# A depthwise convolution moved from TensorE matmuls to ScalarE and VectorE, with a uniform schedule of slots

### What is the reference?

```python
zxbcdt = x @ W_in.T                                  # 1024 -> 4384 channels
z = zxbcdt[..., :D_INNER]                            # 2048 channels
xBC = zxbcdt[..., D_INNER:D_INNER + CONV_DIM]        # 2304 channels
dt = jax.nn.softplus(zxbcdt[..., D_INNER + CONV_DIM:] + dt_bias)
xBC = jnp.transpose(xBC, (0, 2, 1))
xBC = jax.lax.conv_general_dilated(xBC, conv_w[:, None, :], (1,), [(D_CONV - 1, 0)], feature_group_count=CONV_DIM)
xBC = jax.nn.silu(jnp.transpose(xBC + conv_b[None, :, None], (0, 2, 1)))
...
y = _rmsnorm(y * jax.nn.silu(z), norm_w)
```

### What does the change do?

The four taps leave TensorE. ScalarE reads the x unit's bank twice: once scaled by the last tap into an f32 accumulator `cacc`, once as it is into `raw`. VectorE adds the other three taps from `raw` with three instructions of 512 columns. ScalarE applies Silu and the bias, in place for B and C and into a bf16 tile `xc` for the rest. TensorE turns `xc` with four matmuls of 128 columns against the identity, into one of two banks, and ScalarE copies that to `xs_stage`. The banks of z groups and x units grow from two to four, dt has a bank of its own, the z ring grows from three to four tiles, and the `xs_stage` ring shrinks from four to three. The order is now 72 slots of one z group, one turn and one x unit. The diagonal matrices and the bias rows are no longer loaded, and the preparation of the bias rows during attention is gone. The casts of expert weights are spread otherwise: 160 in attention (112 before), none in the first projection (32 before), 32 in the first scan (40 before), 24 in the second projection (32 before). The scatters are issued in the first 32 slots.

```diff
-    IP, CV, YT, B1 = (pb[0], pb[1]), pb[2], pb[2], (pb[3], pb[4])
+    IP, CV, DT = (pb[0], pb[1], pb[3], pb[4]), (pb[2], pb[5]), pb[6]
...
+    def p_slot_pool(g, d, j):
+        if j % 16 == 0 and j < 48:
+            nb = j // 16 + 1
+            if nb >= 2:
+                g.wait_ge(s_ip, z_index(d, 16 * nb - 17) + 1)
+            g.dma_start(wzb[nb % 2][:], wz[d][nb]).then_inc(s_wz[nb % 2], 16)
+        if j % 8 == 1 and j < 64:
+            for t in (2 * (j // 8) + 2, 2 * (j // 8) + 3):
+                p_weights_pool(g, d, t)
+        if d == 0 and j < 32:
+            scatter_pool(g, j)
+        if d and j % 2 == 0 and j < 48:
+            cast_pool(g, 192 + j // 2, 193 + j // 2)
+        if j == 40:
             fold_start_pool(g, d)
...
-    def p_conv_pe(pe, d, n, dts):
...
-            pe.matmul(CV[:], sum3[:], bass.AP(cbr[t % 4], 0, [[128, 96], [0, 4], [1, 128]]),
-                      start=True, stop=False)
-            for kt in range(4):
-                for j in range(D_CONV):
-                    off = q * 512 + kt * 128 + (j if d == 0 else 3 - j)
-                    h = pe.matmul(CV[:, kt * 128:(kt + 1) * 128], raw[:, off:off + 128],
-                                  dg[:, j * 128:(j + 1) * 128],
-                                  start=False, stop=(kt == 3 and j == D_CONV - 1))
+    def p_turn_pe(pe, d, n):
+        e = d * NZ + n - 8
+        pe.wait_ge(s_sc, d * NX + n + 1)
+        if e >= 2:
+            pe.wait_ge(s_cev, e - 1)
+        for kt in range(4):
+            h = pe.matmul(CV[n % 2][:, kt * 128:(kt + 1) * 128],
+                          xc[n % 2][:, kt * 128:(kt + 1) * 128], id16[:],
+                          start=True, stop=True)
         h.then_inc(s_cv, 1)
...
+    def p_raw_act(a, d, n):
+        m, t, q = x_index(d, n), unit(n)[0], quarter(d, n)
         a.wait_ge(s_ip, m + 1)
         if n == 0:
             a.wait_ge(s_pad, d + 1)
+        if n >= 8:
+            a.wait_ge(s_cva, d * NX + n - 5)
         at = q * 512 + (3 if d == 0 else 0)
+        if d * NX + n >= 2:
+            a.wait_ge(s_sc, d * NX + n - 1)
+        a.activation(cacc[n % 2][:], IP[m % 4][:], AF.Identity,
+                     scale=convp[d][:, 5 * t + 3:5 * t + 4])
+        a.activation(rawb[t % 2][:, at:at + 512], IP[m % 4][:], AF.Identity).then_inc(s_ipf, 1)
+    def p_silu_act(a, d, n):
+        t, q = unit(n)[0], quarter(d, n)
+        a.wait_ge(s_cva, d * NX + n + 1)
+        if t < 2:
+            dst = BC[t][:, q * 512:(q + 1) * 512]
+        else:
+            dst = xc[n % 2][:]
+            if d * NZ + n - 8 >= 2:
+                a.wait_ge(s_cv, d * NZ + n - 9)
+        a.activation(dst, cacc[n % 2][:], AF.Silu,
+                     bias=convp[d][:, 5 * t + 4:5 * t + 5]).then_inc(s_sc, 1)
+    def p_conv_dve(v, d, n):
+        t, q = unit(n)[0], quarter(d, n)
+        v.wait_ge(s_ipf, x_index(d, n) + 1)
+        for j in range(D_CONV - 1):
+            off = q * 512 + (j if d == 0 else 3 - j)
+            src, w = rawb[t % 2][:, off:off + 512], convp[d][:, 5 * t + j:5 * t + j + 1]
+            if j:
+                v.drain()
+            h = v.scalar_tensor_tensor(cacc[n % 2][:], src, w, cacc[n % 2][:],
+                                       ALU.mult, ALU.add)
+        h.then_inc(s_cva, 1)
...
     def proj_pe(pe, d):
+        for j in range(NX + 3):
+            if j < NZ:
+                p_z_pe(pe, d, j)
+            if j - 3 >= 8:
+                p_turn_pe(pe, d, j - 3)
+            if j < NX:
+                p_x_pe(pe, d, j)
+            if j == 2:
                 p_dt_pe(pe, d)
+            if dt_step(j) >= 0:
+                p_dt_end_pe(pe, d, dt_step(j))
     def proj_act(a, d):
+        for j in range(NX + 3):
+            if 0 <= j - 2 < NX:
+                p_silu_act(a, d, j - 2)
+            if j < NZ:
+                p_z_act(a, d, j)
+            if j - 3 >= 8:
+                p_stage_act(a, d, j - 3)
+            if j < NX:
+                p_raw_act(a, d, j)
...
```

More of the change, by code:

```diff
@@ L84, in build_program @@
     wdt = [inp(f"wdt{d}", [128, NCH * NHEADS]) for d in range(2)]
-    convdiag = [inp(f"convdiag{d}", [NCONV_CH, 128, D_CONV * 128]) for d in range(2)]
-    convrow = [inp(f"convrow{d}", [1, D_INNER]) for d in range(2)]
-    convbc = [inp(f"convbc{d}", [128, 2]) for d in range(2)]
+    convpar = [inp(f"convpar{d}", [128, NCONV_CH * (D_CONV + 1)]) for d in range(2)]
     dpar = [inp(f"dpar{d}", [128, 3 * NHEADS]) for d in range(2)]
@@ L189, in build_program @@
     eye3_sb = top.tile("eye3_sb", [96, NHEADS], BF16)
-    sum3 = top.tile("sum3", [96, 128], BF16)
     dpar_sb = [top.tile(f"dpar_sb{d}", [128, 3 * NHEADS], F32) for d in range(2)]
-    convbc_sb = [top.tile(f"convbc_sb{d}", [128, 2], F32) for d in range(2)]
+    convp = [top.tile(f"convp{d}", [128, NCONV_CH * (D_CONV + 1)], F32) for d in range(2)]
     mnw = [top.tile(f"mnw{d}", [128, NINNER_CH], F32) for d in range(2)]
@@ L707, in build_program @@
     P_AT = B_AT + 32 * 1024
-    C_AT = P_AT + 29 * 1024
+    C_AT = P_AT + 28 * 1024
     xr = Region(B_AT, P_AT).tile("xn_rows_sb", [128, NTT * D], BF16)
     R = Region(C_AT, LIMIT - 448)
+    ones16 = R.tile("ones16", [128, 128], BF16)
     xmp = [R.tile(f"xm_pre{i}", [128, D], BF16) for i in range(2)]
@@ L954, in build_program @@
     wxb = [R.tile(f"wxb_{i}", [128, NCH * 128], BF16) for i in range(4)]
-    cdg = [R.tile(f"cdg_{i}", [128, D_CONV * 128], BF16) for i in range(4)]
-    cbr = [R.tile(f"cbr_{i}", [96, 128], BF16) for i in range(4)]
+    cacc = [R.tile(f"conv_acc{i}", [128, 512], F32) for i in range(2)]
     R = Region(C_AT, LIMIT)
@@ L970, in build_program @@
     rawb = [R.tile(f"raw_{i}", [128, T + 3], BF16) for i in range(2)]
-    stg = [R.tile(f"xs_stage_{i}", [128, 4 * 256], BF16) for i in range(4)]
+    stg = [R.tile(f"xs_stage_{i}", [128, 4 * 256], BF16) for i in range(3)]
+    xc = [R.tile(f"x_conv{i}", [128, 512], BF16) for i in range(2)]
+    zst.append(R.tile("zst_3", [128, 512], BF16))
     xws = [R.tile(f"xw_stage_{i}", [128, 4 * 256], BF16) for i in range(3)]
@@ L991, in build_program @@
     s_wx = [S(f"s_wx{i}") for i in range(4)]
-    s_cw = [S(f"s_cw{i}") for i in range(4)]
-    s_zst = [S(f"s_zst{i}") for i in range(3)]
+    s_zst = [S(f"s_zst{i}") for i in range(4)]
     s_xst, XST0 = x_ld, 64
@@ L1001, in build_program @@
         S("s_csp"), S("s_w"))
[L1003 to L1021, removed]
+    NX, NZ = 72, 64
@@ L1023, in p_start_pool, with z_index, x_index, unit @@
+    def z_index(d, j):
+        return d * (NX + NZ) + 2 * j
+    def x_index(d, j):
+        return d * (NX + NZ) + (2 * j + 1 if j < NZ else NZ + j)
+    def unit(n):
+        return 2 * (n // 8) + n % 2, n % 8 // 2
+    def quarter(d, n):
+        return unit(n)[1] if d == 0 else 3 - unit(n)[1]
     def p_start_pool(g, d):
-        g.dma_start(wzb[0][:], wz[d][0]).then_inc(s_wz[0], 16)
         for t in range(2):
             p_weights_pool(g, d, t)
+        g.dma_start(wzb[0][:], wz[d][0]).then_inc(s_wz[0], 16)
@@ L1040, in p_step_pool @@
-    def p_step_pool(g, d, k):
-        if k % 4 == 0 and k < 12:
-            nb = k // 4 + 1
+            g.wait_ge(s_ip, x_index(d, 8 * (t // 2) - 9) + 1)
+        g.dma_start(wxb[t % 4][:], wxbc[d][t]).then_inc(s_wx[t % 4], 16)
+    def p_slot_pool(g, d, j):
+        if j % 16 == 0 and j < 48:
+            nb = j // 16 + 1
             if nb >= 2:
-                g.wait_ge(s_ip, z_index(d, 4 * nb - 5, 3) + 1)
+                g.wait_ge(s_ip, z_index(d, 16 * nb - 17) + 1)
             g.dma_start(wzb[nb % 2][:], wz[d][nb]).then_inc(s_wz[nb % 2], 16)
-        for t in range(2, NCONV_CH):
-            if NU(k + 1) <= 8 * (t // 2) < NU(k + 2):
+        if j % 8 == 1 and j < 64:
+            for t in (2 * (j // 8) + 2, 2 * (j // 8) + 3):
@@ L1059, in wx_count, with p_z_pe @@
                    if u % 4 == t % 4 and (dd < d or u <= t))
[L1061 to L1069, removed]
+    def p_z_pe(pe, d, j):
+        m, nb, kt = z_index(d, j), j // 16, j % 16
+        if j % 16 == 0:
             pe.wait_ge(s_wz[nb % 2], 16 * (d * 2 + nb // 2 + 1))
-        if m >= 2:
-            pe.wait_ge(s_ipf, m - 1)
+        if m >= 4:
+            pe.wait_ge(s_ipf, m - 3)
         for c in range(NCH):
-            h = pe.matmul(IP[m % 2][:], xnb[c][:, kt * 128:(kt + 1) * 128],
+            h = pe.matmul(IP[m % 4][:], xnb[c][:, kt * 128:(kt + 1) * 128],
                           wzb[nb % 2][:, c * 512:(c + 1) * 512],
@@ new lines, in p_stage_act @@
+    def p_stage_act(a, d, n):
+        t, i = unit(n)[0], d * 32 + (n - 8) // 2
+        a.wait_ge(s_cv, d * NZ + n - 7)
+        if n % 2 == 0 and i >= 3:
+            a.wait_ge(s_xst[i % 3], XST0 + 16 * (i // 3))
+            a.wait_ge(s_xwd, i - 2)
+        a.activation(bass.AP(stg[i % 3], (t % 2) * 128, [[4 * 256, 128], [256, 4], [1, 128]]),
+                     CV[n % 2].ap([128, 4], [1, 128]), AF.Identity).then_inc(s_cev, 1)
+    def p_conv_dve(v, d, n):
[9 more added lines that the diff above has]
```

(96 more changed lines are left out.)

190 lines of the change are left out of this document (27 added, 163 removed).

### What did one profiled run look like?

How to read it: one execution, slowest core, us unless ns; L and a number is a source line. 1 busy time by engine, 2 the same in 40 slices (tenths; PEclk the granted TensorE clock), 3 DMA queues, 4 the chain that set the end, 5 groups by cost and what they waited for, 6 DMA issues and landing times.

```text
span 3731.6 us, 61041 instructions; the slowest of 8 cores (3701.6 to 3731.6 us)
## 1 busy us (share of the span) xinstructions
PE 3315.7 (89%) x21538; PEld 1659.1 (44%) x21538; DVE 1457.5 (39%) x1936; ACT 1608.4 (43%) x2915; POOL 487.2 (13%) x681
## 2 busy tenths in 40 slices
PE   4889999999999669687989889798899899999899
PEld 2233333244444435344455545454555455555444
DVE  5446655633655741011455511113665211111155
ACT  2768888712030233232477633232777332332210
POOL 1153400001010222210100011100000000000021
PEclk9999999999999779898999999898999999999999
DMA  8967730025344446955666547766333566566534
GB/s 183 188 79 90 91 51 1 12 38 82 71 69 82 115 119 140 179 118 141 119 159 168 131 84 148 128 135 171 130 137 120 198 251 216 220 244 253 210 119 150
DMA packets 236434, 497.91 MB, mean 133 GB/s; under 512 B 21744, under 2 KB 123632, under 8 KB 225776
## 3 DMA queue, kind: packets, MB, share of 16 engines
q0 software_dynamic: 80208, 267.05, 35.7%
q1 hardware_dynamic: 155936, 226.96, 19.4%
HBM read 502.21 MB, written 182.19 MB: 183 GB/s over the span
## 4 chain that ended last, share of the span: by engine, by line
PE 68%; DMA 9%; ACT 6%; DVE 5%; issue 4%; SPq 3%; another core or an unknown queue 3%; ACTq 1%; DVEq 1%; POOL 1%; POOLq 0%
PE pair L1859 8%; PE pair L631 6%; PE pair L1086 6%; PE pair L617 5%; PE pair L1414 5%; PE pair L424 5%; PE pair L1074 5%; DMA yg<-y_rows 3%; PE pair L410 3%; PE pair L385 3%; PE pair L1343 3%; PE pair L1873 3%; PE pair L1891 3%; DMA zs<-zst 2%
## 5 line engine op out<-in xcount | busy, mean ns | idle before, releaser
L542 ACT ACTIVATE Ebuf<-pair 128x1024 bf16<-128x1024 f32 x512 | 514.6, 1030 | 160.7 <-PE pair L412 159.7
L1859 PE MATMUL pair<-xgT,wset 128*128 128x384 bf16 x2304 | 388.1, 327 | 20.2 <-DVE geT L1984 18.9
L1086 PE MATMUL pair<-xna,wxb 128*128 128x512 bf16 x1152 | 266.3, 391 | 64.1 <-ACT zst L1163 57.3
L424 PE MATMUL pair<-Ebuf,vnat 128*128 128x512 bf16 x1024 | 306.6, 380 | 2.5 <-DVE cev L490 0.9
L1859 PEld LDWEIGHTS pair<-xgT,wset 128*128 128x128 bf16 x2304 | 223.5, 98 | 168.3 <-issue 25.1
L1984 DVE TENSOR_TENSOR geT<-silu,pair 128x384 bf16<-128x384 bf16 x144 | 78.5, 553 | 528.7 <-PE pair L1859 276.8
L1485 ACT ACTIVATE L<-pair,lbias 128x128 bf16<-128x128 f32 x1024 | 280.7, 409 | 5.0 <-PE pair L1379 2.1
L1242 DVE TENSOR_TENSOR xw_stage<-xs_stage,wcol 128x1024 bf16<-128x1024 bf16 x64 | 78.4, 1225 | 507.9 <-ACT xs_stage L1176 447.7
L1414 PE MATMUL pair<-wfold,yT 128*128 128x512 bf16 x1024 | 268.0, 411 | 0.0
L1074 PE MATMUL pair<-wzb,xna 128*128 128x512 bf16 x1024 | 248.2, 387 | 14.4 <-DVEq L210 10.2
L631 PE MATMUL pair<-ffn_h,wpjb 128*128 128x512 bf16 x1024 | 227.6, 381 | 5.1 <-DMA wpjb<-wproj 5.1
(11 more groups left out here) (239 smaller groups left out, 5078.4 us busy)
## 6 DMA issues: line engine op xcount, KB each, us to landing
web<-we POOLq DMA_DIRECT2D x192, 256.0 KB, 20.6
wfcb<-wfc POOLq DMA_DIRECT2D x64, 256.0 KB, 4.0
wpjb<-wproj POOLq DMA_DIRECT2D x16, 1024.0 KB, 8.6
zs<-zst SPq DMA_DIRECT2D x128, 128.0 KB
xs<-xs_stage SPq DMA_DIRECT2D x64, 256.0 KB, 9.0
xw<-xw_stage SPq DMA_DIRECT2D x64, 256.0 KB, 5.4
xwb<-xw SPq DMA_DIRECT2D x32, 512.0 KB, 4.3
xsb<-xs SPq DMA_DIRECT2D x32, 512.0 KB, 5.3
```

Source lines behind the costliest of these rows:

```text
L424: i = pe.matmul(bank[:], vnat[p % 2][:, lo:lo + 128], Ebuf[g % 4][:, par * 512:(par + 1) * 512], start=(kt == 0), stop=(kt == NTT - 1))
L542: a.activation(Ebuf[g % 4][:], SC[g % 2][:], AF.Exp, bias=-12.0, scale=0.125).then_inc(a_exp, 1)
L1086: h = pe.matmul(IP[m % 2][:], wxb[t % 4][:, c * 128:(c + 1) * 128], xnb[c][:, q * 512:(q + 1) * 512], start=(c == 0), stop=(c == NCH - 1))
L1859: i = pe.matmul(bank[:, 0:TS], ws_[w][:, at:at + 128], xgT[j % 2][:, dc * TS:(dc + 1) * TS], start=(dc == 0), stop=(dc == NCH - 1))
```

### How fast was the old version?

| what | value |
| --- | --- |
| time, median of 3 | 3729.19 us (3727.27 to 3729.24) |
| the profiled execution | 3733.14 us, span of the slowest core 3731.6 us |
| spans of the eight cores | 3701.6 to 3731.6 us |
| PE busy | 3315.7 us (89%) |
| ACT busy | 1608.4 us (43%) |
| DVE busy | 1457.5 us (39%) |
| granted TensorE clock, by core | 0.951 to 0.955 |
| chain that ended last | PE 68%, DMA 9%, ACT 6%, DVE 5%, issue 4% |

### Faster or slower?

The kernel now needs 4.9% less time.

The new kernel takes 0.9514 of the old one's time (95% interval 0.9486 to 0.9541): about 3548 us where the old one took 3729.22 us in the same comparison, 181 us less. The forecast was 3595 us, 134 us less, in a range of 3555 to 3645 us.

What follows compares the result with a forecast made beforehand. TensorE was taken to set the pace in both projections, except where z stores hold ScalarE back. 3729 - 130 (matmuls) - 24 (bank waits) + 20 (new stops, dt steps, longer end chain) = 3595 us, range 3555 to 3645 us.

Steps and rivals of the forecast that it cites:

- 65 us a direction, 130 us in all: Both projections: diagonal and bias matmuls leave TensorE, turns return; 86 us by busy time, taken as 65 us a direction.
- ScalarE's five and VectorE's three and a half instructions: Per slot in the projections: ScalarE five of 0.60 us, 3.0 us; VectorE 2.7 us; both fit under TensorE's 4.1 us.
- The slot was put at 4.1 us: Projections: a slot costs TensorE 16 matmuls at 0.24 us and 0.27 us for the turn, about 4.1 us.
- the stop at the fold's loads: Both projections: z stores wait where the fold's loads fill the DMA engines; stays, 20 to 30 us a direction.
- 20 us more charged for new stops: 20 us added in all for new stops from store and scatter crowding, the dt steps and the longer chain at the end.
- 24 us counted as gained from shorter bank waits: Projections: the convolution's wait for its only bank, 19.6 us in the first direction, goes; counted 12 us a direction.
- The window that the forecast read as 20 us of nothing: Old kernel, at the fold's loads: TensorE said to do nothing for 20 us while the DMA share is 1.07.
- What the forecast took for relief: Projections: fewer casts and no diagonals relieve the DMA engines; no separate size given.
- The way to a slower kernel: Three-engine chain and two staging rings stall on stores in most slots, 6.5 us a slot, about 3940 us; slower 0.03.

### Why the forecast had the direction right and the size too small

**The main cause: TensorE had less to do.** The forecast took the convolution's matmuls off TensorE, put the turns back, and counted 65 us a direction, 130 us in all, as gained. The traces show TensorE's busy time falling by 71 us in the first projection (335.5 to 264.9 us) and 64 us in the second (329.6 to 265.3 us), 135 us together. With most of that work given back to the new kernel, 53 us of busy time a direction and nothing else changed, the mean span of the cores rose by 80 us of the 183 us gained. So the busy time was sized well, and it is the largest single part of the gain. That all of it lies on the path, as the forecast said, is not borne out: the kernel that has only these matmuls too many hides 27 of 107 us in waits that the faster kernel has, for the stores and, in the last units, for VectorE. At that rate the whole 135 us would be worth some 100 us, an estimate from 80/107.

**The paces of the other engines held, but for the end of the stage.** The forecast said that ScalarE's five and VectorE's three and a half instructions fit under TensorE's slot of one z group, one turn and one x unit. They do where z groups and x units alternate. The slot was put at 4.1 us and is 3.69 us, since the 0.24 us per matmul came from busy sums that include overlaps; the new kernel's rows give 136.5/576 = 0.24 us as well, and back to back eight matmuls take 1.73 us. VectorE's 0.69 us per tap is 0.751 us. So VectorE needs 3 x 0.751 + 0.61 = 2.9 us per unit, under 3.69 us but over the 1.95 us of a slot with only an x unit, and it sets the pace of the last eight units (18.88 us busy of 20). That is where the turns wait for Silu, some 10 us a direction.

**The step that failed: "the stop at the fold's loads stays, 20 to 30 us a direction, since a fourth z tile buys only one slot", with 20 us more charged for new stops.** With 24 us counted as gained from shorter bank waits, that made a net gain of 4 us from waiting. (The window that the forecast read as 20 us of nothing has 1.30 us of work in it; the stop itself was 29.1 us there, so its size was read well.) The measured gain is 44 us: idle time fell by 35 us in the first projection and 9 us in the second. TensorE's wait for the z evacuation, which stands behind the stores, fell from 32.8 to 8.6 us in the first projection and stayed at 23 us in the second. So in total the forecast of this wait held in the second projection and failed in the first. The longest single wait fell in both, from 29.6 to 4.0 us and from 22.8 to 9.5 us (means of the cores). Of the 44 us, then, 24 us are the first stop and 18 us the bank waits, and the 20 us charged for new stops did not show. Three things act on this wait.

- What remains of the change when the buffers, the casts and the matmuls are put back as they were: the order by slots, the diagonal and bias loads gone, the convolution on the other engines. That kernel waits as long in total as the old one (33.6 us in the first projection), but its longest wait is 8.7 us, where the old kernel's was 29.6 us. So most of the one long stop went with this part. The old trace shows what the order may have to do with it: the z store that TensorE waited for was issued by the sync engine only after two other stores had taken 8.95 and 14.35 us to issue, and then took 22.90 us to land. In the new kernel z stores and others alternate. No run tried the order by itself.
- The buffers. With two banks and three z tiles put back and all DMA as in the new kernel, it took 3595.82 us, 48 us more, and the store wait was 25.3 and 41.3 us. More than half of the 25.3 us lay ahead of the fold's loads, where the old kernel waited 0.3 us. Such new stops are what the forecast charged 20 us for, and the new buffers absorb them. It had priced the fourth tile at one slot and had not priced the four banks. Which of these carries most was not tried apart.
- The casts. The first projection no longer has any. With 24 back in it, its store wait was 27.7 us; with the 24 of the second projection moved to the first scan, that one's wait fell from 23.2 to 8.8 us and the kernel took 3538.23 us. The DMA engines are as full at the fold's loads as before (a share of 1.08). The Trainium skill, *DMA: Bandwidth & Descriptors*, "Issuing engines are not separate DMA queues", says that transfers issued by different engines run on the same 16 DMA engines and interleave; the runs agree, as casts issued by GpSimd lengthen the wait for stores issued by the sync engine by 19 us.

**What the forecast took for relief was a trade.** It said that fewer casts relieve the projection, and counted nothing for attention. The casts did relieve it, but the 48 that went to attention cost there: the old kernel with the new placing of the casts has a first projection 29 us shorter and 30 us more ahead of it, and the same time (ratio 1.0016). In the new kernel this does not show as a loss, because the preparation of the bias rows, which also stood between GpSimd and the weights of attention, went at the same time. Without bias rows, all ahead of the first projection takes 1319 us with 112 casts in attention, 1323 us with 136 and 1342 us with the 160 of the new kernel, against 1339 us in the old one with 112. So about 20 us gained and 23 us paid cancel in a stage that seems untouched, and it is the last 24 casts that cost. The forecast had neither. That the 20 us come from the bias rows is argued from the diff and from the wait for the weights, 26.5 us in the old kernel and gone here; it was not tried by itself.

**The rest.** The convolution's waits for its one bank were 22.2 + 5.4 us in the first projection and 9.4 + 5.7 us in the second. They are gone, and the turn waits for Silu instead, 13.8 and 11.4 us (core 5), a gain of 14 and 4 us where 12 and 12 were counted. With the matmuls, the small rings and the old casts all put back, the kernel took 3658.11 us, so 73 us of the gain come from what remains: 20 us ahead of the projections, 50 us in them. The parts overlap, since what one leaves idle another fills, and single prices do not add up to the whole.

**The way to a slower kernel** was a chain that stalls on its staging rings in most slots, at 6.5 us a slot. It did not occur: the ring of `xs_stage`, cut from four to three, cost TensorE no wait that the trace shows.

### What carries over to other kernels?

The busy time of work that is taken from the engine that sets the pace is easily priced from its rows. How much of it shows in the time depends on the waits around it: here 80 of 107 us. So look at the stops as well. The same DMA share of 1.08 stopped TensorE for 20 us, for 12 us or hardly at all. Ring depth, an even order of producers and a lighter queue all act on the same stop, so price them together, and look at its longest wait beside the total: two kernels with a total of 33 us had one stop of 30 us and six short ones. Background transfers have a price wherever they are put. Before moving them, look for the load that waits behind them in the queue of the same issuing engine; here 24 casts cost some 16 us in a projection, 6 us in the first scan, and in attention 19 us for the last 24 of 160 but 4 us for the 24 before them.

### What did the runs show of the hardware that was not expected?

- A per-partition scalar operand costs time. The VectorE instruction on 512 columns takes 691 ns with constants and 751 ns with a tap from a tile, 60 ns more. These two differ in the type of an input as well; a pair that does not, `tensor_scalar` from an f32 bank to bf16, takes 692 ns with a constant (128 instructions in the feed-forward) and 751 ns with a bias from a tile (64 in attention). On ScalarE the plain copy of a bank takes 599 ns and the one scaled by a tap 689 ns, 90 ns more. The Trainium skill, *ScalarE: Activation LUTs*, "What ACT_TABLE_LOAD costs", says that each pointer operand of an activation adds about 93 ns; the trace agrees, with 90 ns.
- Full DMA engines need not stop TensorE: at a share of 1.08 it was busy for 19.60 us of 20 in the first projection of the new kernel, for 7.73 us of 20 in its second (2180 to 2200 us), and for 0.00 us of 20 in the second projection of the old one.
- Issuing a store can take long while they are full: on the sync engine of the old kernel the stores of `xw_stage` took 0.63 us each in the median and up to 14.58 us.
- In such a stop the granted clock fell, to means of 0.60 to 0.64 over 20 us in the old kernel's windows and 0.67 in the second projection of the new one, so most of each stretch was at the lower of the two levels (1.2 of 2.4 GHz). In the first projection of the new kernel, which has no such stop, it stayed at 1.00 there. The 32 matmuls right after the old kernel's first stop took 9.87 us, 0.31 us each, against 0.216 us at the full clock, some 3 us more.
